# Attention products of a conditioned self-attention: one head at a time in 64x64 tiles, results banked by head parity

**Profiler page.** How to read it: one execution, slowest core, us unless ns; L and a number is a source line. 1 busy time by engine, 2 the same in 40 slices (tenths; PEclk the granted TensorE clock), 3 DMA queues, 4 the chain that set the end, 5 groups by cost and what they waited for, 6 DMA issues and landing times.

```text
span 480.2 us, 21978 instructions
## 1 busy us (share of the span) xinstructions
PE 438.4 (91%) x8571; PEld 401.9 (84%) x8571; DVE 400.7 (83%) x1039; ACT 324.7 (68%) x742; POOL 287.2 (60%) x335
## 2 busy tenths in 40 slices
PE   3886999999999999999999999999999999899745
PEld 1786889898989998989989998999999899798634
DVE  5786898988888888999888888889988888777751
ACT  3340577777777777777777777778777777666653
POOL 3132576666666666766666766677666666655641
PEclk9997999999999999999999999999999999979995
DMA  7634331222222111122222221112222111101101
GB/s 227 248 70 134 73 113 45 68 68 67 67 68 67 45 56 55 44 67 67 67 67 67 67 57 49 55 43 63 67 67 67 46 45 45 45 4 49 46 23 44
DMA packets 38455, 32.77 MB, mean 68 GB/s; under 512 B 3279, under 2 KB 37278, under 8 KB 38046
## 3 DMA queue, kind: packets, MB, share of 16 engines
q1 hardware_dynamic: 38422, 32.43, 23.9%
q10 hardware_dynamic: 8, 0.00, 0.0%
HBM read 15.12 MB, written 8.39 MB: 49 GB/s over the span
## 4 chain that ended last, share of the span: by engine, by line
PE 38%; DVE 22%; issue 14%; POOL 11%; DVEq 2%; ACT 1%; POOLq 1%; ACTq 0%
DVE scores L799 10%; PE proj L1057 8%; PE s_all L1007 8%; PE proj L967 7%; PE s_all L1016 6%; POOL scores L401 6%; PE proj L990 5%; DVE zT_lo L682 3%; POOL h_lo L409 3%; DVE score_max L809 3%; PE av_ps L1030 2%; POOL x_all L415 2%; DVE h_silu L855 1%; DVE q_blocks L786 1%; DVEq L799 1%
## 5 line engine op out<-in xcount | busy, mean ns | idle before, releaser
L401 POOL TENSOR_TENSOR scores<-scores,score_max 128x512 f32<-128x512 f32 x128 | 145.8, 1150 | 143.8 <-DVE score_max L809 143.8
L799 DVE TENSOR_TENSOR scores<-s_all,mask_bias 128x512 f32<-128x512 f32 x128 | 84.8, 683 | 28.3 <-PE s_all L1007 26.5
L541 ACT ACTIVATE h_half<-proj,shift,gain 128x64 f32<-128x64 f32 x256 | 79.3, 414 | 40.6 <-PE proj L1042 40.6
L809 DVE TENSOR_REDUCE score_max<-scores 128x8 f32<-128x512 f32 x128 | 84.5, 681 | 2.2
L1016 PE MATMUL s_all<-ident,scores 128*128 128x128 f32 x512 | 69.3, 278 | 10.5 <-DVE scores L799 6.8
L530 ACT ACTIVATE probs_T<-s_all 128x512 f32<-128x512 f32 x128 | 69.2, 594 | 13.7 <-PE s_all L1016 13.6
L1030 PEld LDWEIGHTS av_ps<-v_blocks,probs_T 128*64 128x64 f32 x2048 | 64.6, 141 | 10.4 <-issue 10.2
L1030 PE MATMUL av_ps<-v_blocks,probs_T 128*64 128x34 f32 x2048 | 68.5, 227 | 4.7 <-issue 4.7
L1016 PEld LDWEIGHTS s_all<-ident,scores 128*128 128x128 f32 x512 | 57.1, 142 | 17.1 <-DVE scores L799 10.2
L967 PE MATMUL proj<-zT_hi,w_hi 128*128 128x256 f32 x252 | 57.6, 311 | 1.6 <-ACT h_half L541 0.8
L1007 PE MATMUL s_all<-k_rows,q_blocks 32*64 32x64 f32 x4096 | 51.3, 231 | 3.3 <-DVE bias_row L721 1.2
(11 more groups left out here) (102 smaller groups left out, 871.9 us busy)
## 6 DMA issues: line engine op xcount, KB each, us to landing
v_blocks<-v_stage SPq DMA_DIRECT2D x128, 68.0 KB, 2.1
x_all<-in_x SPq DMA_DIRECT2D x32, 256.0 KB, 2.9
out_dram<-x_all SPq DMA_DIRECT2D x32, 256.0 KB, 2.2
mask_bias<-in_mask_BxS_ff SPq DMA_DIRECT2D x3, 1280.0 KB, 8.3
w_emb<-in_L_cond_emb_w SPq DMA_DIRECT2D x1, 1024.0 KB, 8.4
probs_T<-in_L_cond_q_w SPq DMA_DIRECT2D x1, 256.0 KB, 3.0
probs_T<-in_L_cond_k_w SPq DMA_DIRECT2D x1, 256.0 KB, 3.3
probs_T<-in_L_cond_v_w SPq DMA_DIRECT2D x1, 256.0 KB, 3.8
```

Source lines behind the costliest of these rows:

```text
L401: pool.tensor_tensor(scores[:, b, :, :], scores[:, b, :, :], score_max[:, b, :].rearrange("p (j o) -> p j o", o=1).broadcast_to((P, J, N)) ...
L541: last = nc.scalar.activation(h_half[:, c, b, :], y_ps[:, c * UT + b * N:c * UT + (b + 1) * N], ACT.Identity, scale=gain[:, c, bass.ds(u * ...
L799: nc.vector.tensor_tensor(scores[:, b, :, :].rearrange("p (x g) m -> p x g m", g=C), s_all[:, :].rearrange("p (x b g m) -> p b x g m", x=H ...
L809: nc.vector.tensor_reduce(score_max[:, b, :], scores[:, b, :, :], AX.X, ALU.max)\
```

**Timings so far.**

- time, median of 3 runs: 480.38 us (480.04 to 485.03)
- time of the profiled execution: 482.01 us
- its span: 480.2 us
- granted TensorE clock, mean: 0.971
- TensorE matmuls busy: 438.4 us, 91% of the span
- TensorE weight loads busy: 401.9 us, 84%
- VectorE busy: 400.7 us, 83%
- ScalarE busy: 324.7 us, 68%
- GpSimd busy: 287.2 us, 60%

**Task.**

```python
xn = layer_norm(x, norm_w, norm_b)                       # x: (128, 64, 256) float32
q = (xn @ q_w + q_b).reshape(Bx, Tx, H, -1)              # H = 16 heads of 16 channels
k = (xn @ k_w + k_b).reshape(Bx, Tx, H, -1)
att = jnp.einsum('bnhl,bmhl->bnmh', q, k)
att = att + (1.0 - mask) * -1000000.0
att = jax.nn.softmax(att, axis=2)
v = ((xn @ v_w + v_b) * src_mask[:, :, None]).reshape(Bx, Tx, H, -1)
y = jnp.einsum('bnmh,bmhl->bnhl', att, v).reshape(Bx, Tx, Dx)
e = jax.nn.silu(emb) @ emb_w + emb_b
scale, shift = jnp.split(e[:, None, :], 2, axis=2)
h = layer_norm(y, sb_norm_w, sb_norm_b) * (1.0 + scale) + shift
return x + (jax.nn.silu(h) @ out_w + out_b)
```

**Change tried.** The block-diagonal `v_blocks` becomes the dense `v_rows`, in which the partitions hold the keys for the two head parities and no zeros stand; its two fills with zeros on GpSimd go, and the first transfer of v waits for the ones in `v_stage` alone. Each attention matmul of 128 rows and 34 columns becomes two of 64 rows and 17 columns, one for each parity, which write to two banks, so that a bank holds one parity of both token tiles instead of both parities of one token tile. VectorE therefore inverts and scales by parity, both after the attention of both tiles. The waits for the operands are put ahead of the transposes of z, and are for the whole unit.

```diff
-    VW = 2 * VC
-        v_blocks = [sb(f"v_blocks{p}", [P, NT, 2, 2, J, VC]) for p in range(2)]
+        v_rows = [sb(f"v_rows{p}", [P, NT, 2, J, VC]) for p in range(2)]
+        y_by_half = y_yn[:, 0, :, :].rearrange("p t (j a l) -> p a (t j) l", a=2, l=L)
...
                     for a in range(2):
-                        sp.dma_start(v_blocks[p][64 * a:64 * a + 64, :, b2, a, :, :],
+                        sp.dma_start(v_rows[p][64 * a:64 * a + 64, :, b2, :, :],
                                      v_stage[64 * b2:64 * b2 + 64, :, a, :, :]).then_inc(v_placed[p], 16)
-            sp.wait_ge(fills_done, 2)
+            sp.wait_ge(v_ones_ready, 1)
...
-            for p in range(2):
-                pool.memset(v_blocks[p][:, :, :, :, :, :], 0.0).then_inc(fills_done, 1)
-            pool.wait_ge(fills_done, 2)
...
-            def heads_of(t):
-                return av_ps[t][:, 0:H * VC].rearrange("p (h c) -> p h c", c=VC)
+            def heads_of(a):
+                return av_ps[a][:, 0:NT * J * VC].rearrange("p (h c) -> p h c", c=VC)
...
-                dve.wait_ge(av_done, u * NT + (t + 1))
+                dve.wait_ge(av_done, (u + 1) * NT)
...
                 nc.vector.tensor_tensor(
-                    y[:, t, :].rearrange("p (h l) -> p h l", l=L), heads_of(t)[:, :, 0:L],
-                    inverse_of(t).broadcast_to((P, H, L)), ALU.mult).then_inc(y_done, 1)
+                    y_by_half[:, a, :, :], heads_of(a)[:, :, 0:L],
+                    inverse_of(a).broadcast_to((P, H, L)), ALU.mult).then_inc(y_done, 1)
...
+            def wait_for_attention_operands(u, p):
+                pe.wait_ge(exp_done, (u + 1) * UB)
+                pe.wait_ge(v_placed[p], placed_before(u + 2, p))
+                if since(u, 1):
+                    pe.wait_ge(y_done, u * NT)
+                else:
+                    pe.wait_ge(mod_ready, 1)
+
             def attend(u, p, t):
-                pe.wait_ge(exp_done, u * UB + 2 * (t + 1))
-                pe.wait_ge(v_placed[p], placed_before(u + 2, p))
-                if since(u, 1):
-                    pe.wait_ge(y_done, (u - 1) * NT + (t + 1))
-                elif t == 1:
-                    pe.wait_ge(mod_ready, 1)
                 for j in range(J):
+                    at = (t * J + j) * VC
                     for b2 in range(2):
-                        last = nc.tensor.matmul(av_ps[t][64 * b2:64 * b2 + 64, j * VW:(j + 1) * VW],
-                                                probs_T[:, t, j, b2 * N:(b2 + 1) * N], v_blocks[p][:, t, b2, :, j, :],
-                                                start=True, stop=True)
+                        for a in range(2):
+                            rows = slice(64 * a, 64 * a + 64)
+                            last = nc.tensor.matmul(av_ps[a][64 * b2:64 * b2 + 64, at:at + VC],
+                                                    probs_T[rows, t, j, b2 * N:(b2 + 1) * N],
+                                                    v_rows[p][rows, t, b2, j, :], start=True, stop=True)
                 last.then_inc(av_done, 1)
...
+                if is_unit(u - 1):
+                    wait_for_attention_operands(u - 1, 1 - p)
                 if is_unit(u + 1):
                     transpose_z(u + 1)
```

More of the change, by code:

```diff
@@ L193, in cond_self_attention_kernel @@
         ones_ready = sem("ones_ready")
-        fills_done = sem("fills_done")
         v_ones_ready = sem("v_ones_ready")
@@ L810, in find_max, with inverse_of, invert_sums, form_y @@
                     .then_inc(max_done, 1)
-            def heads_of(t):
-                return av_ps[t][:, 0:H * VC].rearrange("p (h c) -> p h c", c=VC)
-            def inverse_of(t):
-                return inv_sum[:, t, :].rearrange("p (h o) -> p h o", o=1)
-            def invert_sums(u, t):
-                dve.wait_ge(av_done, u * NT + (t + 1))
-                nc.vector.reciprocal(inverse_of(t), heads_of(t)[:, :, L:VC]).then_inc(inv_done, 1)
-            def form_y(u, t):
-                dve.wait_ge(inv_done, u * NT + (t + 1))
+            def heads_of(a):
+                return av_ps[a][:, 0:NT * J * VC].rearrange("p (h c) -> p h c", c=VC)
+            def inverse_of(a):
+                return inv_sum[:, a, :].rearrange("p (h o) -> p h o", o=1)
+            def invert_sums(u, a):
+                dve.wait_ge(av_done, (u + 1) * NT)
+                nc.vector.reciprocal(inverse_of(a), heads_of(a)[:, :, L:VC]).then_inc(inv_done, 1)
+            def form_y(u, a):
+                dve.wait_ge(inv_done, u * NT + (a + 1))
                 if since(u, 1):
@@ L1019, in transpose_scores, with attend @@
                 last.then_inc(pt_done, 1)
-            def attend(u, p, t):
-                pe.wait_ge(exp_done, u * UB + 2 * (t + 1))
+            def wait_for_attention_operands(u, p):
+                pe.wait_ge(exp_done, (u + 1) * UB)
                 pe.wait_ge(v_placed[p], placed_before(u + 2, p))
                 if since(u, 1):
-                    pe.wait_ge(y_done, (u - 1) * NT + (t + 1))
-                elif t == 1:
+                    pe.wait_ge(y_done, u * NT)
+                else:
                     pe.wait_ge(mod_ready, 1)
+            def attend(u, p, t):
                 for j in range(J):
+                    at = (t * J + j) * VC
                     for b2 in range(2):
-                        last = nc.tensor.matmul(av_ps[t][64 * b2:64 * b2 + 64, j * VW:(j + 1) * VW],
-                                                probs_T[:, t, j, b2 * N:(b2 + 1) * N], v_blocks[p][:, t, b2, :, j, :],
-                                                start=True, stop=True)
+                        for a in range(2):
[3 more added lines that the diff above has]
+                                                    v_rows[p][rows, t, b2, j, :], start=True, stop=True)
                 last.then_inc(av_done, 1)
@@ L1160, in _ @@
                 iteration(u, u % 2)
+            wait_for_attention_operands(LAST, LAST % 2)
             attend(LAST, LAST % 2, 0)
```

**Forecast.** VectorE's masks were taken to end last or level beside TensorE's work, so 0.36 us a unit counted only in about five early units: 1.8 us saved, some tenths returned at the end, giving 479.0 us, range 474.5 to 486.0.

**After the run.** The kernel now needs 3.6% more time.

The changed kernel takes 499.37 us (median of 4 runs, 496.82 to 505.77) against 480.21 us (4 runs): 1.0363 times as long, 95% interval 1.0264 to 1.0462. It is slower by 3.6%; 479.0 us had been forecast. The ratio compares the means of the fast executions alone, without the slow one of 505.77 us. The profiled execution took 499.98 us.

The account below looks back on a forecast made before the run.

Parts of the forecast that it names:

- units outside the loop cost what units in the loop cost, or less: Straight-line units: priced from mid-loop records, 32 ns for old attention, 12.4 ns for scores, with no extra cost outside the loop.
- some five early units even gain 1.8 us: Early units with attention on the chain that ends last: 5 x 0.36 = 1.8 us saved.
- a unit's attention at 1.7 us: TensorE's attention, 128 records with overlapping row halves: 1.7 us instead of 2.06, so 0.36 us saved a unit.
- the scores' 12.4 ns a record: Score matmuls in 32x64 tiles: 128 records in 1.59 us, taken as the lower limit for the new attention.
- The named way to a slower kernel: Attention in each unit: two row groups, 24.8 ns a record, some 26 us more, 506 us; slower by over 1%: 0.19.
- in the loop a shorter attention wins nothing: Most units: shorter attention only lengthens TensorE's wait for VectorE's masks, 0.29 us in the stretch shown.
- The joint waits ahead of the transposes of z: Operand waits before attention: cost nothing, since the scores already waited for the exponentials.
- The inversions were to take back some tenths at the end: End of the kernel: both inversions wait for the whole attention, costing some tenths of a us.
- The two fills that went: GpSimd's zero fills: removing them gains nothing, as GpSimd then waits up to 11.5 us for VectorE.

**Why the prediction was wrong.**

The prediction was 479.0 us, no change; the kernel ran 499.37 us, slower by 3.6%, outside the range of 474.5 to 486.0 us. The main cause: TensorE stops for its own program where the code is met for the first time, the change puts 128 more instructions into each attention there, and behind the longer stops the granted clock falls to half. The stops on matmuls grew from 7.1 to 14.2 us. With the new form only in the 6 straight-line units the kernel took 499.08 us; with it only in the 26 looped units, 484.03 us; the kernel before took 480.09 us beside these runs.

**The step that failed: that units outside the loop cost what units in the loop cost, or less.** The prediction read a record's price from a stretch in the middle of the loop, let some five early units even gain 1.8 us, and put the arrival of the longer program at nothing. But what is first met there is program, and the transfers on the instruction queue count it: 17 of 16 KB before, 21 after, 18 with the new form in the loop alone and 20 with it in the straight-line units alone. The program text holds eight attentions (two ahead of the loop, two in it, four behind); 64 more records each, with a weight load to every matmul, are 8 x 128 = 1,024 instructions, or 4 x 256, and the two and six attentions of the other two kernels are 1 x 256 and 3 x 256. TensorE ran 21,238 matmul and weight-load records in all, far more than the 21 x 256 that were brought, so the loop was not brought again at each turn. In the trace of iteration 2 (the last one ahead of the loop) the stops are 2.05 and 2.66 us, 256 matmul and weight-load records apart; with 128 instructions put ahead of the program, the stop in that attention moved from record 118 to record 54. A wait for data would have stayed.

The Trainium skill, "Runtime: NRT & Kernel Launch", section "Instruction fetch mechanics", says that an engine's program is refilled in blocks of 16 KiB, or 256 instructions, and calls the cost of crossing a block's edge mostly hidden. The size agrees with the trace; the hiding does not where records cost 12.4 to 16 ns at the full clock: in or right beside such runs of the changed kernel nine edges cost 0.2 to 2.7 us of TensorE's time each, eight of them 0.9 us and more, and the measurement decides.

**What made 7 us more of stops into 18 us: above all the clock.** In iteration 2 the two stops are 4.7 of the 9.1 us; the rest, 4.4 us, is TensorE's work at half clock: the granted clock of the stretch is 0.70 instead of 1.00, that is part of the stretch at 1.2 GHz instead of 2.4, and four transposes took 1.11 us instead of 0.66. At the end the stretch behind unit 31's scores grew from 32.8 to 37.6 us at 0.63 instead of 0.79, with one stop of 2.01 us and then the last attention, 3.61 us instead of 2.06. That the stop alone brought the clock down there isn't shown: it was back at full from 470.8 to 474.1 us, TensorE waited 1.27 and 0.56 us for its operands in that time, and then it fell again. Some 0.6 us of the 4.8 are the inversions that now wait for both token tiles: with the old attention kept at the end and its 2.06 us, 9.36 us still passed from its start to the transposes of y, against 8.76 before. The sum: 1.3 us to the start of iteration 2, 9.1 us in it, 1.3 us up to the first repeated turns of the loop, about 1.5 us in the loop, 4.8 us at the end: 18.0 us of span. Without the 7.1 us of stops, the loop's 1.5 and the inversions' 0.6 some 9 us are left, by estimate most of it work at half clock.

**The mis-sized term: a unit's attention at 1.7 us.** It took 2.06 us in the loop, as before, and so the forecast's gain was not there. The forecast took the scores' 12.4 ns a record, with four groups of 32 rows at work, as a near bound. Two halves of 64 rows gave 16 ns a record. If the halves ran side by side, that is 32 ns for a record in its half, the old 32 ns with all 128 rows: halving the moving columns from 34 to 17 bought nothing, and halving the rows was paid with twice the records. The Trainium skill, "TensorEngine Tiling (Array Packing)", section "Instruction Overhead", says that a matmul has a floor of about 60 columns' time and warns against splitting a dimension that is already small; the unchanged 32 ns agrees with the warning; the size of the floor isn't shown here.

**The named way to a slower kernel had the wrong mechanism.** It charged 24.8 ns a record in every unit, 506 us in all. In the loop a record took 16 ns, and an iteration grew by 0.06 us on average.

**What held, and what was not tried.** That in the loop a shorter attention wins nothing, since the score transposes wait for VectorE's masks there, was not tried, as attention did not get shorter; the waits for the masks are still there (7.4 us on weight loads against 10.2). The joint waits ahead of the transposes of z were to cost nothing. In iteration 1 TensorE waited 1.47 us at them, but the stop behind them was shorter, 2.48 us against 3.74, and attention went on at 43.54 us, as before at 43.51. With them in every unit and the old attention in the straight-line units iteration 2 took 13.45 us, against 13.3 before. They or the later inversions account for the 0.06 us of each looped iteration: with the old attention in the loop and these two kept, an iteration took 13.36 us, against 13.34 in the changed kernel and 13.28 before. The inversions were to take back some tenths at the end; it was about 0.6 us. The two fills that went brought no earlier start: the first scores began at 19.36 us against 18.98 us.

What stays open: the kernel with the new form in the loop alone is 0.9% above the one before (interval 0.5 to 1.3%), and only about 1.6 us of that, 0.3%, is seen in the loop's repeated turns; the first turn took 2.3 us more, but the end less in the same execution. Nor is it settled why some edges cost 0.2 us and others 2.7 us; with the mask loads moved to the start two of three early stops went, those ahead of which the DMA engines had been busy for a share of 0.89, and the one at 0.24 stayed, in one execution. What a stop costs through the clock is read from its stretch alone: behind a stop of 0.90 us the clock fell, behind one of 0.95 it did not.

**What to carry to other kernels.**

Price a change that multiplies small TensorE instructions twice: in the loop by the records there, and in code met for the first time by how fast 256 instructions run through. A row with idle time that ends on "issue" in the middle of a run of like instructions is the sign, and the kernel before already showed 4.7 us of it on the attention line. Look at the shortest dimension first: where halving the columns leaves a record's time as it is, smaller tiles only add instructions.

**What the runs showed of the hardware.**

- TensorE's program came in pieces of 256 instructions (16 KB): 1,024 instructions more in the text brought four transfers more, and the stops stood at the same count modulo 256. Edges in runs of records of 12 to 16 ns (at the full clock) stopped it for up to 2.7 us in the changed kernel (3.7 us once in the kernel before, at records of 32 ns); edges among projections, whose records follow each other by 0.12 us, left no stop.
- 32 matmuls of one column at the very start, which add work and no result, moved the stops by 64 matmul records; the one execution took 495.6 us, against 496.8 to 505.8 us, and whether that is their doing isn't shown.
- A stop of 2.05 us, from 57.4 us on, was followed by a stretch at half clock, from 57.8 to 71.3 us, with another stop of 2.66 us in it. The iteration grew by 9.1 us, about twice the 4.7 us of the stops.
